# The last attention batch and the feed-forward tile of a decoder layer, with x worked on earlier

### What does this kernel compute?

```python
# x: (8, 224, 512), context: (8, 750, 512); 16 heads of 32, feed-forward width 2048
x = x + self_attention(layernorm(x))                      # no softmax, causal, gated, then a layer norm
q, k, v = heads(layernorm(x) @ w_q), heads(ctx @ w_kv[:, :512]), heads(ctx @ w_kv[:, 512:])
logits = q @ k.T / sqrt(32) + (row - column) * w_rel      # one factor of w_rel for each head
x = x + merge(softmax(logits) @ v) @ w_proj               # cross attention
def bitlinear(a, w):                                      # a rounded to 255 levels by row, w to -1, 0, 1
    a_q = clip(round(a * 127 / max|a|), -128, 127) * max|a| / 127
    return a_q @ ternary(w).T
n = layernorm(x)
x = x + bitlinear(silu(bitlinear(n, w_gate)) * bitlinear(n, w_up), w_down)
```

### What does the change do?

The statistics, scale and rounding of the first two feed-forward tiles of x move into slots of the last attention batch, and the first gate and up product moves into its last slot. The last output projection moves behind the gate and up products of the second tile. In the first two slots of the last batch GpSimd adds up four of the six tiles of exponentials, and TensorE makes the denominators of the other two tiles. Half of the last keys are packed by DMAs that GpSimd issues. The ternary weights are placed in another order, gate and up ahead of down. In a feed-forward tile VectorE takes the scale of x of tile i + 2 at its start, rounds it after the second multiplication, and takes statistics of tile i + 3 there; GpSimd rounds tile i + 2 and then normalises tile i + 3. In self-attention the rounding of the weights is spread differently over the batches. The diff, cut:

```diff
-    clip_early = {4: range(4, 8), 5: range(11, 15), 6: range(18, 22)}
-    clip_late = {3: range(0, 4), 4: range(8, 11), 5: range(15, 18), 6: range(22, 24)}
+    clip_early = {4: range(4, 8), 5: range(12, 16), 6: range(20, 24)}
+    clip_late = {3: range(0, 4), 4: range(8, 12), 5: range(16, 20)}
...
-    x_raw = take("sums", 0, D)
+    x_raw = take("x", 0, D)
...
     x_big = sb("x_big", [P, 1])
...
+    xm = take("x", 2 * D, D)
+    xq = take("x", 3 * D, D // 2, BF16)
+    xq_T = take("sums", 0, D // 2, BF16).rearrange("p (k c) -> p k c", k=KT)
     deq = sb("deq", [P, 3])
     gate = take("packed_q", 0, 2 * CW).rearrange("p (a c) -> p a c", a=2)
...
         def rest():
-            load_x(1)
             sp.wait_ge(x2_stored, (x2.shape[0] - 1) * DMA)
             sp.wait_ge(*places["context_read"])
             load_x(2)
             load_residual(0)
-            turn_hidden(0)
-            load_x(3)
-            for i in range(1, WHOLE - 3):
-                load_residual(i)
-                turn_hidden(i)
-                load_x(i + 3)
-            sp.wait_ge(x2_stored, x2.shape[0] * DMA)
-            for i in range(WHOLE - 3, TILES - 1):
-                load_residual(i)
-                turn_hidden(i)
+            for i in range(TILES - 1):
+                if i + 3 == WHOLE:
+                    sp.wait_ge(x2_stored, x2.shape[0] * DMA)
                 if i + 3 < TILES:
                     load_x(i + 3)
+                if i > 0:
+                    load_residual(i)
+                turn_hidden(i)
             load_residual(TILES - 1)
 
-        return first_x, rest
+        return first_x, second_x, rest
 
     def gpsimd(pool):
...
-        def rest():
+
+        def rest(store_outputs):
+            normalised(2)
             round_x(2)
+            normalised(3)
+            store_outputs()
             store(0)
-            with pool.Fori(1, TILES - 2) as i:
-                rstd(i + 2)
-                normalise(i + 2)
+            with pool.Fori(1, TILES - 3) as i:
                 round_x(i + 2)
+                normalised(i + 3)
                 store(i)
+            round_x(LAST)
+            store(TILES - 3)
             store(TILES - 2)
             store(TILES - 1)
             pool.wait_ge(stored, TILES * DMA)
 
-        return prepare, third_x, rest
+        return normalised, round_x, rest
 
     def scalar(act):
...
@@ -1280,40 +1276,45 @@
             dve.wait_ge(y_full, i)
             V.tensor_copy(hq_T[:, 0:HALF].rearrange("p k c -> p (k c)"), psT[0]).then_inc(hq_T_ready, 1)
 
-        def scale_first():
-            largest_x(0)
-            scale_x(0)
+        def scaled(i):
+            largest_x(i)
+            scale_x(i)
+
+        def round_first():
             dequantisers(0)
             round_x(0)
 
-        def body(i, prep):
+        def body(i, prep, ahead):
             dequantisers(i + 1)
             if prep:
-                statistics(i + 2)
+                scaled(i + 2)
             hidden(i + 1, 0)
-            second_half(i, prep)
-
-        def second_half(i, prep):
             hidden(i + 1, 1)
             if prep:
-                largest_x(i + 2)
-                scale_x(i + 2)
+                round_x(i + 2)
+            if ahead:
+                statistics(i + 3)
             hidden(i + 1, 2)
-            if prep:
-                round_x(i + 2)
             hidden(i + 1, 3)
             hidden_scale(i + 1)
             if prep:
                 add_residual(i)
 
-        def second_x():
-            largest_x(1)
-            scale_x(1)
-
-        def round_second_x():
+        def second_half_of_second_tile(take_outputs):
+            hidden(1, 1)
+            scaled(2)
+            hidden(1, 2)
+            round_x(2)
+            statistics(3)
+            hidden(1, 3)
+            hidden_scale(1)
+            take_outputs()
+            add_residual(0)
+
+        def first_tile():
+            hidden(0, 0)
+            hidden(0, 1)
             round_x(1)
...
-        def rest():
+        def rest(take_outputs):
             largest_hidden(1, 0)
             down_dequantiser(0)
-            second_half(0, True)
-            with dve.Fori(1, TILES - 2) as i:
-                body(i, True)
-            body(TILES - 2, False)
+            second_half_of_second_tile(take_outputs)
+            with dve.Fori(1, TILES - 3) as i:
+                body(i, True, True)
+            body(TILES - 3, True, False)
+            body(TILES - 2, False, False)
             round_first_half(LAST)
...
-        def body(i, prep):
+        def body(i, prep, outputs=None):
             for c in range(NC):
                 gate_up(i + 1, c)
-            if is_first(i):
-                for full_read, count in places["outputs_read"]:
-                    pe.wait_ge(full_read, count)
+            if outputs is not None:
+                outputs()
             down(i, 0)
             if prep:
                 turn_x(i + 2)
             down(i, 1)
 
...
-        def rest():
+        def rest(outputs):
             for c in range(1, NC):
                 gate_up(0, c)
             turn_x(1)
-            body(0, True)
+            body(0, True, outputs)
             with pe.Fori(1, TILES - 2) as i:
                 body(i, True)
             body(TILES - 2, False)
+            for full_read, count in places["outputs_read"]:
+                pe.wait_ge(full_read, count)
             for half in range(2):
                 turn_hidden(TILES - 1, half)
...
     TURN_AT = 12
+    last_counts = (3, 2, 0, 1, 1, 2, 1, 2, 2, 1, 1)
+    last_halves_at = [range(sum(last_counts[:k]), sum(last_counts[:k + 1])) for k in range(BEATS)]
+    LAST_SLOT = NG * B - 1
+    SHORT = LAST_SLOT - 2
+    PART_SUMS = 3
+
+
+    halves_of = lambda n: last_halves_at if n > SHORT else halves_at
+    sums_of = lambda n: SUMS if n < NG * (B - 1) else PART_SUMS if n <= SHORT else 0
...
     ]
-    FIRST_X_AT, SCALE_X_AT = 7, 11
+    X_STATS_AT = {(1, 7): 0, (3, 1): 1}
+    X_SCALE_AT = {(2, 3): 0, (3, 8): 1}
...
 
             def place_weights(n, pieces):
 
...
@@ -1689,29 +1706,30 @@
             load_x(1)
             pack_keys(0, 1)
             pack_queries(0, 1)
+            ffn_first_x, ffn_second_x, ffn_rest = ffn_sync(sp)
             for b in range(B):
+                if b == B - 1:
+                    ffn_first_x()
                 pack_keys(b, 2)
                 if b + 2 < B:
                     load_x(b + 2)
                 if b == B - 1:
-                    place_weights(2, range(0, 4))
+                    place_weights(1, range(4, 8))
                 pack_keys(b, 3)
                 load_residual(b)
                 if b + 1 < B:
                     pack_queries(b + 1, 0)
                     pack_keys(b + 1, 0)
                     if b + 1 == B - 1:
-                        place_weights(0, range(0, 4))
+                        place_weights(0, range(0, 8))
                     pack_keys(b + 1, 1)
                     if b + 1 == B - 1:
-                        place_weights(0, range(4, 6))
+                        place_weights(1, range(0, 2))
                     pack_queries(b + 1, 1)
                     if b + 1 == B - 1:
-                        place_weights(0, range(6, 8))
-            ffn_first_x, ffn_rest = ffn_sync(sp)
-            place_weights(2, range(4, 8))
-            ffn_first_x()
-            place_weights(1, range(0, 8))
+                        place_weights(1, range(2, 4))
+            ffn_second_x()
+            place_weights(2, range(0, 8))
             ffn_rest()
 
         @block.gpsimd
...
+                for m in range(sums_of(n)):
                     i, a = divmod(m + 1, 2)
                     tile = pT[:, (s + i) % 2, :, a * N:(a + 1) * N]
                     if m in (0, 1, 3):
                         wait_apart(pool, exp_done, UNITS * n + HG * (i + 1), pool_passed)
                     before = pT[:, s % 2, :, 0:N] if m == 0 else p_sum[:]
                     if m > 0:
-                        pool.wait_ge(p_summed, SUMS * n + m)
+                        pool.wait_ge(p_summed, summed_before(n) + m)
                     nc.gpsimd.tensor_tensor(p_sum[:], before, tile, ALU.add).then_inc(p_summed, 1)
-                pool.wait_ge(p_summed, SUMS * (n + 1))
+                pool.wait_ge(p_summed, summed_before(n + 1))
+
+            def pack_last_keys():
+
+                for j in (2, 3):
+                    for what in ("K3a", "K3b"):
+                        pool.wait_ge(read[bank_of[what, B - 1]], use_of[what, B - 1])
+                    pool.wait_ge(st_full, UNITS * (LAST_SLOT - 2) + LAST_STEP + j + 1)
+                    for r, part in enumerate((0, 1, 0)):
+                        pool.dma_start(k4[HD * r:HD * (r + 1), 1, j, :].bitcast(F32),
+                                       k_st[HD * j:HD * (j + 1), part, :].bitcast(F32)).then_inc(last_packed[j - 2], DMA)
 
             def load_context(b, piece):
...
@@ -1796,21 +1825,24 @@
```

(103 more changed lines are left out.)

61 lines of the change are left out of this document (25 added, 36 removed).

### Where does the old version spend its time?

How to read it: one execution, slowest core, us unless ns; L and a number is a source line. 1 busy time by engine, 2 the same in 40 slices (tenths; PEclk the granted TensorE clock), 3 DMA queues, 4 the chain that set the end, 5 groups by cost and what they waited for, 6 DMA issues and landing times.

```text
span 1195.5 us, 23930 instructions
## 1 busy us (share of the span) xinstructions
PE 1144.0 (96%) x9101; PEld 874.7 (73%) x9101; DVE 790.4 (66%) x1442; ACT 558.5 (47%) x936; POOL 597.1 (50%) x476
## 2 busy tenths in 40 slices
PE   8999999998889999999999999999999998899997
PEld 7787788886768878778778788788878875344443
DVE  7667667777566566666566566566665554678885
ACT  4344424434245445445445444444444444376673
POOL 6011166674335665666666665675675402333430
PEclk8999999999999999999999999999999999999999
DMA  6545838545644244244344344344344568244543
GB/s 198 174 148 166 241 105 259 189 148 158 149 116 102 57 117 128 64 115 123 81 110 114 81 126 106 80 126 111 75 118 103 113 132 159 60 107 112 130 107 79
DMA packets 126882, 149.05 MB, mean 125 GB/s; under 512 B 71537, under 2 KB 83957, under 8 KB 126756
## 3 DMA queue, kind: packets, MB, share of 16 engines
q1 hardware_dynamic: 114979, 125.84, 40.8%
q0 software_dynamic: 11792, 21.81, 5.7%
q10 hardware_dynamic: 8, 0.00, 0.0%
HBM read 68.96 MB, written 17.51 MB: 72 GB/s over the span
## 4 chain that ended last, share of the span: by engine, by line
PE 74%; DVE 14%; issue 4%; ACT 4%; DMA 2%; SPq 1%; ACTq 0%; DVEq 0%; POOL 0%
PE xa_psR L2100 29%; PE sa_psR L61 14%; PE xa_psO L2154 8%; PE xa_psM L2130 7%; PE xa_psS L2114 6%; DVE xa_k_space L1246 3%; PE sa_psE L840 3%; DVE xa_m_part L1946 3%; DVE ff_h_big L1251 1%; ACT xa_q_space L1135 1%; DVE sa_et L575 1%; PE sa_psO L857 1%; PE xa_psO L2164 1%; DMA w_tern<-sa_tern 1%; PE xa_psR L2057 1%
## 5 line engine op out<-in xcount | busy, mean ns | idle before, releaser
L1946 DVE TENSOR_REDUCE xa_m_part<-xa_psM 112x1 f32<-112x376 f32 x512 | 266.2, 545 | 229.8 <-PE xa_psM L2130 227.1
L1867 ACT ACTIVATE space<-xa_psS 125x448 f32<-125x448 f32 x384 | 208.4, 545 | 185.4 <-PE xa_psS L2114 183.5
L1756 POOL TENSOR_TENSOR xa_sum_space<-xa_sum_space,space 125x896 f32<-125x896 f32 x112 | 238.3, 2128 | 96.4 <-ACT space L1867 92.0
L2130 PE MATMUL xa_psM<-xa_k,xa_q 104*112 104x376 f32 x512 | 160.3, 352 | 8.4 <-DVE xa_m_part L1946 5.4
L2114 PE MATMUL xa_psS<-xa_q,xa_k 104*125 104x224 f32 x768 | 144.4, 270 | 1.1 <-ACT space L1867 1.1
L2114 PEld LDWEIGHTS xa_psS<-xa_q,xa_k 104*125 104x125 f32 x768 | 136.3, 186 | 5.4 <-ACT space L1867 2.0
L2130 PEld LDWEIGHTS xa_psM<-xa_k,xa_q 104*112 104x112 f32 x512 | 87.5, 176 | 30.1 <-DVE xa_m_part L1946 11.0
L1739 POOL TENSOR_SCALAR xa_oT_hi<-xa_o_f 128x224 fp32r<-128x224 f32 x32 | 24.8, 775 | 158.4 <-DVE xa_o_f L1962 158.4
L2154 PE MATMUL xa_psO<-space,cv 125*32 125x224 f32 x1536 | 95.6, 361 | 0.8 <-ACT space L1867 0.8
L2100 PE MATMUL xa_psR<-xa_cT_hi,w_lo 128*128 128x376 f32 x256 | 91.2, 356 | 0.0
L2100 PE MATMUL xa_psR<-xa_cT_hi,w_hi 128*128 128x376 f32 x256 | 85.9, 336 | 0.6 <-DVE xa_cT_lo L1936 0.6
(11 more groups left out here) (215 smaller groups left out, 2605.0 us busy)
## 6 DMA issues: line engine op xcount, KB each, us to landing
xa_k<-xa_k_st SPq DMA_DIRECT2D x384, 94.0 KB, 2.2
xa_q<-xa_q_st SPq DMA_DIRECT2D x192, 56.0 KB, 2.3
cv<-in_L_ffn_w_gate_dram SPq DMA_DIRECT2D x16, 512.0 KB, 4.7
cv<-in_L_ffn_w_up_dram SPq DMA_DIRECT2D x16, 512.0 KB, 4.3
cv<-in_L_ffn_w_down_dram SPq DMA_DIRECT2D x16, 512.0 KB, 4.7
cv<-in_ctx_dram POOLq DMA_DIRECT2D x7, 1000.0 KB, 12.1
w_tern<-sa_tern SPq DMA_DIRECT2D x24, 256.0 KB, 3.8
sa_x_raw<-in_x_dram SPq DMA_DIRECT2D x8, 448.0 KB, 5.4
```

Source lines behind the costliest of these rows:

```text
L1756: nc.gpsimd.tensor_tensor(p_sum[:], before, tile, ALU.add).then_inc(p_summed, 1)
L1867: nc.scalar.activation(pT[:, (s + i) % 2, j], psS[0:KB, (HG * i + j) % EXP_BANKS, 0:2 * N], ACT.Exp).then_inc(exp_done, 1)
L1946: V.tensor_reduce(m_part[:, t, jj, seg:seg + 1], psM[0:T, seg, 0:SEG], AX.X, ALU.max).then_inc(mx_read, 1)
L2130: M.matmul(psM[0:T, seg, 0:SEG], q4[0:ROWS, g, jj, t * T:(t + 1) * T], k4[0:ROWS, g % 2, jj, seg * SEG:(seg + 1) * SEG], start=True, stop= ...
```

### How long did it take before?

| what | value |
|---|---|
| time, median of 3 runs | 1196.55 us (1196.15 to 1197.9) |
| profiled execution: its own time, its span | 1197.07 us, 1195.5 us |
| TensorE busy | 1144.0 us (96%) |
| VectorE busy | 790.4 us (66%) |
| ScalarE busy | 558.5 us (47%) |
| GpSimd busy | 597.1 us (50%) |
| chain that ended last | TensorE 74%, VectorE 14%, issue 4%, ScalarE 4%, DMA 2% |

### What was expected?

Attention was taken as bound by TensorE, with gains where TensorE is not full: 5.8 + 1.5 (step) + 2 (last batch) + 3.9 (tiles) = 13.2 us, so about 1184 us, between 1178 and 1194 us.

### What happened to the run time?

Change in run time: -0.75%.

The changed kernel takes 1186.88 us (median of 5 runs, 1185.4 to 1190.4), the kernel before 1196.55 us beside it (5 runs, 1195.18 to 1198.33). The ratio is 0.9925 with a 95% interval of 0.9911 to 0.9938: 0.75% faster. The profiled execution took 1188.37 us by its own time, and its span is 1186.7 us.

The account below looks back on a forecast made before the run.

Parts of the forecast that it names:

- The step into the feed-forward layer: From last attention slot to first down product: 5.8 us for the projection plus 1.5 us for down products at full clock.
- the last batch: Last attention batch: weights placed earlier, keys packed over two queues and fewer products with ones give back about 2 us.
- The output projection: Step into feed-forward: moved behind the second tile's gate and up products, where TensorE idles for the transposing DMA; 5.8 us.
- The clock of the first down products: After the step's wait: the first down product took 2.80 us; down products then run at full clock, 1.5 us.
- The feed-forward tile: Scale of x fills VectorE's gate wait, rounding leaves the multiplications; hidden scale 0.35 us earlier, 3.9 us over 11 tiles.
- The rival: Last batch: earlier weights delay key packing, TensorE waits some 18 us, about 1201 us; slower by over 0.2%: chance 0.09.

### Why the prediction came out right, and which of its terms were wrong

**The total.** 1184 us were expected, 1178 to 1194, and 1186.88 us were measured: 9.7 us less by the medians, 0.75% by the ratio, where 12.5 us had been expected (the sum of 13.2 us by itself gives 1183.4). The direction and the range held, but that the total came so near is in part luck. The step into the feed-forward layer was put 2.5 us too high, the last batch gave a loss instead of 2 us, and the end of the kernel lost 2.2 us that no term had; against that stands a gain of about 3 us in self-attention, which no term had either.

**The main cause: TensorE no longer waits for the transposing DMAs ahead of the first down product, 4.8 us with the products behind that wait.** In the kernel before TensorE stood idle 5.50 us between the last attention product and the first down product. The last 3.40 us of that were for the DMAs that transpose the first hidden tile, and the two down products behind them took 2.80 and 2.50 us, at a granted clock of 0.68. After the change it stood idle 2.74 us, none of it for these DMAs, and the products took 1.90 and 1.89 us at a clock of 1.00. With the first gate and up product counted where it now stands, in the last slot, 3.1 us were won ahead of the down products and 1.7 us in them.

Two parts of the change end that wait. The first is a store that no longer runs beside the DMAs. In the kernel before, GpSimd issued the 448 KB store of the last attention rows at 1036.59 us, just as the hidden tile was transposed, which took 5.5 us; in the changed kernel the store is issued at 1038.08 us, behind the transposes, and these take 3.3 us. Two kernels that differ in the place of that store alone, both with the output projection ahead of the feed-forward products, show what it costs: with the store ahead of GpSimd's work on x the transposes took 5.3 us instead of 3.2, the first down product came 2.3 us later, and the next gate product 4.0 us later (29.41 against 25.39 us after the last attention product). The Trainium skill, "DMA: Bandwidth & Descriptors", section "Issuing engines are not separate DMA queues", says that DMAs started by different engines run on the same 16 DMA engines and interleave; the trace agrees, with 3.2 us alone and 5.3 us beside a store of another queue.

The second is the projection, which now fills the wait. In the changed kernel the transposes are issued from 1029.43 us, and TensorE works on the projection until 1036.51 us. In the kernel before the wait ended 5.84 us after the first issue; an estimate from that is that even transposes slowed by the store would have been ready at about 1035.3 us, before the projection ended. So each of the two could have ended half of the wait or more without the other. The shares can't be measured apart: the stored rows need the projection, so that moving the projection behind the products makes the store late as well.

**The output projection, 5.8 us expected: the term that was mis-sized.** The prediction counted the whole projection as taken off the chain, because TensorE idled for the transposing DMA behind the second tile's products. That the projection would fill that wait held; the size didn't. The wait was 3.40 us, and all idle time of TensorE in the step was 5.50 us, so that 5.8 us were not there to be won. The projection's 5.56 us now end right where the first down product begins, and what they exceed the wait by is still on the chain. Last slot and step together lost 3.1 us (39.71 to 36.62). With the projection alone put back ahead, and the store still late, the way from the last attention product to the first down product took 21.77 us, against 20.95: only 0.8 us, because the late store, which the prediction didn't see, had already taken most of it: in the two kernels that differ in the store alone, TensorE idled 5.47 us of that way with the early store and 3.04 with the late one.

**The clock of the first down products, 1.5 us expected, 1.67 us found.** Size and reason were right: TensorE no longer idles ahead of them, and the two halves up to the next gate product took 5.35 us before and 3.68 after. With the projection ahead and the store early the products took 2.64 and 2.66 us again; with the projection ahead and the store late they stayed at 1.89 us.

**The self-attention edits, not in the sum, about 3 us.** The prediction had no term for them, which puts them at nothing. Before, the 1500 KB load of the context stood in SyncE's queue ahead of the last ternary stores, which then took 11.0 us to land, and ScalarE waited 7.75 us for one of them before it could split the next weights at 279.01 us; after, the stores land in 2.3 us and the split begins at 270.40 us. With both edits, the spread of the rounding and the place of that load, put back the kernel took 1192.01 us, the first turn of maxima came 2.83 us later, and ScalarE's wait of 7.7 us was back; by the ratios the pair is worth 3.1 us. Neither edit works alone: with only the old spread the load behind the stores came 4.5 us too late for TensorE (1196.6 us), with only the old place of the load ScalarE waited 10.9 us (1198.07 us), both as slow as the kernel before. The first stretch got 4.46 us shorter in the traces; the other 1.6 us stand beside the granted clock from 320 to 340 us, 0.91 in the one trace of before against 1.00, and what made that isn't shown.

**The feed-forward tile, 3.9 us expected, 2.4 to 3.9 us found.** The mechanism was right in the main: the scale of x moved into VectorE's wait for the first gate (0.78 to 0.35 us). But the rounding did not leave the multiplications, it went from between the third and fourth to between the second and third, beside the statistics. There the two cost VectorE 1.35 us where the scale had cost 1.26, so that the way from the first to the fourth multiplication went from 5.89 to 5.65 us, and a tile got 0.24 us shorter (11.23 to 10.99 us) and not 0.35. With the old order alone put back a tile took 11.22 us again, with the wait of 0.78 us, and the kernel 1191.15 us. Ten tiles at 0.24 us are 2.4 us, the stretch of the tiles in the traces lost 3.08 us, and by the ratios the order is worth 3.9 us.

**The last batch, a gain of 2 us expected, 0.9 us lost in the trace.** The first of its slots got 1.5 us shorter (23.52 to 21.99); 32 of TensorE's products with ones are gone from it, whose sums GpSimd makes now, but no run put these back. The third took 2.6 us longer (18.01 to 20.61). The scale of x, taken in its beat 3, held up VectorE's maxima, and TensorE waited 1.29 us for them; the granted clock of the slot fell from 0.91 to 0.83. With the scale two beats later that wait was gone, the clock was 0.91, and the slot took 18.66 us; the time of that kernel, 1186.13 us, isn't told apart from the changed kernel's. The loss is often larger: in eight other traces with these two slots as in the changed kernel the second and third slot together took 38.46 to 43.14 us, against 38.67 in its own trace and 36.28 in the one of before. The first gate and up product in the last slot made that slot 2.16 us longer and the step behind it about as much shorter: with it put back behind the slot the two together took 36.43 us, against 36.62.

**The rival.** That weights placed earlier would hold up the packing of keys, and cost 18 us, did not happen: TensorE's waits of the last batch in the trace after are for VectorE's maxima (6.4 us in all) and ScalarE's exponentials (1.9 us), and none is for keys.

**What took some back.** The final down product, 3.61 us before, took 5.08 us at the end of the changed kernel, and the granted clock of the last 19 us was 0.91 against 0.97. It isn't this one execution alone: in seven of the nine other traces of the changed kernel with one part altered it took 4.7 to 5.3 us, in two 3.61. Why the clock falls there stays open.

**The sum.** By the stretches of the two traces: self-attention -4.5 us (2.8 of it the pair of edits), the last slot, the step and its products -4.8, the tiles -3.1, the seven batches before the last +0.5, the last batch up to its last slot +0.9, the end +2.2: -8.8 us in the spans.

### What carries over to other kernels?

Work that an engine does elsewhere wins no more than the idle time that it fills there: here 5.56 us of products went into a wait of 3.40 us, and the rest stayed on the chain. And it is worth knowing what made the gap, by looking which other transfers run while the DMA that is waited for runs, since here delaying one store alone took it from 3.25 to 0.93 us. A large load that nobody needs soon doesn't belong ahead of small stores that somebody waits for in the same queue; and two edits that hold each other up, such as the order of a queue and the time at which its data are ready, have to be tried together, since either alone showed no gain. Work moved from a step into a busy slot of the same engine moves its time along with it.

### What did the hardware show that had not been expected?

- Two transposing DMAs of a rounded hidden half tile take 3.2 to 3.3 us alone and 5.3 to 5.5 us beside one 448 KB store of another queue, in five traces.
- A 256 KB store takes 2.3 us to land, and 11.0 us behind a 1500 KB load of the same queue. The Trainium skill, "DMA: Bandwidth & Descriptors", section "Queues, rings and completion order", says that on each DMA engine descriptors are consumed in ring order; the trace agrees, with those 2.3 and 11.0 us.
- A wait of TensorE cost more than its length: behind the 3.25 us for the transposes the two down products took 2.64 and 2.66 us, 1.5 us more than at 1.89 us each, at a granted clock of 0.68; behind waits of 1.72 and 0.93 us for the same DMAs they took 1.89 us. In five runs of the changed kernel the mean granted clock lay between 0.989 and 0.995, and the times between 1190.4 and 1185.4 us.
